# Reordering the start and the last pair of three attentions in an eight-core kernel

### What does this kernel compute?

```python
query = _split_heads(q @ Wq + bq)      # 256 rows
key_ = _split_heads(k @ Wk + bk)       # 512 context rows
value = _split_heads(v @ Wv + bv)
scores = jnp.einsum('bhqd,bhkd->bhqk', query, key_) * scale
scores = jnp.where(mask == 0, NEG_INF, scores)
attn = jax.nn.softmax(scores, axis=-1)
ctx = jnp.einsum('bhqk,bhkd->bhqd', attn, value)
...
return ctx @ Wo + bo
```

### What does the change do?

In the narrow attentions: leading units 2 and 3 both go ahead of the shifts of pair 0, and unit 2 ahead of the `keep_warm` matmuls or of the V piece that stood before it; the second V piece goes behind the shifts. ACT takes the second V piece out after its first copy of `qs` instead of ahead of it. Where nothing stands beside, the keep-warm matmuls here become 4 (they were 2 and 3, and 2 more in layer 3). The identity matmuls for mask or bias become one of 512 columns per block and term instead of two of 256, and for the first two blocks they are put ahead of the waits for K and for `qs`. In the last pair the four blocks go first half of head 14, first half of head 15, second half of 14, second half of 15, and the last group's values wait for 30 exponentials (30 of 32) instead of 31 before they start.

```diff
@@ -332,6 +332,12 @@
     def dve_blocks(self, i):
         return sum(self.on_dve(k) for k in range(i))
 
+    def block(self, i):
+
+        if i >= 4 * (HP - 1):
+            return 2 * (HP - 1) + i % 2, i % 4 // 2
+        return i // 2, i % 2
+
     def project(self, pe):
         c, s = self.core, self.s
         pe.wait_ge(*self.norm.s["xT_cp"].at(QC))
@@ -416,21 +422,33 @@
             ins = pe.matmul(c.ps[2 * (u % 2) + k][:, :], c.qz[r, i, q * P:q * P + P], self.k16[r, :], start=True, stop=True)
         ins.then_inc(s["s1"].sem, 1)
 
-    def scores(self, pe, n, hf):
-
-        c, s = self.core, self.s
-        i, h, bank, R = 2 * n + hf, head_at(n), c.ps[4 + hf], self.rows
+    def extras(self, i):
+
+        c, hf = self.core, self.block(i)[1]
+        if self.on_dve(i):
+            return []
+        kc = slice(2 * hf, 2 * hf + 2)
+        return [c.mcol[:, kc, :]] if self.masked else [c.fcol[:, m, kc, :] for m in range(3)] if self.biased else []
+
+    def add_extras(self, pe, i):
+
+        for m, e in enumerate(self.extras(i)):
+            pe.matmul(self.core.ps[4 + i % 2][:, :], self.core.identb[:, :], e, start=(m == 0), stop=False, skip_group_check=True)
+
+    def scores(self, pe, i, added=False):
+
+        c, s, R = self.core, self.s, self.rows
+        n, hf = self.block(i)
         if i >= 2 and self.on_dve(i - 2):
             wait(pe, s["biased"], self.dve_blocks(i - 1))
         else:
             wait(pe, s["exped"], i - 1)
+        if not added:
+            self.add_extras(pe, i)
         for k in range(2):
-            kc, o = 2 * hf + k, bank[:, k * S:k * S + S]
-            extra = [c.mcol[:, kc, :]] if self.masked and not self.on_dve(i) else \
-                [c.fcol[:, m, kc, :] for m in range(3)] if self.biased and not self.on_dve(i) else []
-            for m, e in enumerate(extra):
-                pe.matmul(o, c.identb[:, :], e, start=(m == 0), stop=False)
-            ins = pe.matmul(o, c.ks[0:R, h, kc * P:kc * P + P], c.qs[0:R, n, :], start=not extra, stop=True)
+            kc = 2 * hf + k
+            ins = pe.matmul(c.ps[4 + i % 2][:, k * S:k * S + S], c.ks[0:R, head_at(n), kc * P:kc * P + P], c.qs[0:R, n, :],
+                            start=not self.extras(i), stop=True, skip_group_check=True)
         ins.then_inc(s["s2"].sem, 1)
 
     def value_bank(self, g):
@@ -442,7 +460,7 @@
         c, s = self.core, self.s
         if kc == 0:
 
-            pe.wait_ge(*s["exped"].at(8 * g + 7))
+            pe.wait_ge(*s["exped"].at(8 * g + (7 if g < GROUPS - 1 else 6)))
             if g < GROUPS - 1:
                 wait(pe, s["u_cp"], g)
         if kc == KC // 2:
@@ -464,12 +482,16 @@
     def before_scores(self, pe):
 
         c, s = self.core, self.s
-        for signal in self.late_waits:
-            pe.wait_ge(*signal)
         pe.wait_ge(*self.kv.s["ks_in"].at(16 * PARTS))
         pe.wait_ge(*c.shift_rows.at(16))
         if self.layer == 1:
             pe.wait_ge(*self.kv.s["km_in"].at(16))
+
+    def before_extras(self, pe):
+
+        c = self.core
+        for signal in self.late_waits:
+            pe.wait_ge(*signal)
         if self.masked:
             pe.wait_ge(*c.mcol_done.at(2))
         if self.biased:
@@ -478,11 +500,15 @@
     def pair_scores(self, pe, b):
 
         s = self.s
+        if b == 0:
+            for i in range(2):
+                self.add_extras(pe, i)
+            self.before_scores(pe)
         pe.wait_ge(*s["slots_cp"].at(b + 1))
         if 2 * b == GROUP:
             pe.wait_ge(*self.kv.s["ks_rest"].at(16 * PARTS))
-        self.scores(pe, 2 * b, 0)
-        self.scores(pe, 2 * b, 1)
+        self.scores(pe, 4 * b, added=b == 0)
+        self.scores(pe, 4 * b + 1, added=b == 0)
 
     def tensor(self, pe, project_values=None, beside=None):
         c, s, lead = self.core, self.s, self.lead
@@ -496,25 +522,21 @@
         pe.wait_ge(*c.picks.at(PART_SLOTS))
         self.slots(pe, 0)
         pe.wait_ge(*s["q_p0"].at(2))
+        self.leading(pe, 2)
         if beside is None:
-            keep_warm(c, pe, c.ps[6], 2)
+            keep_warm(c, pe, c.ps[6], 4)
         else:
             beside(pe, 0)
-        self.leading(pe, 2)
-        if beside is None:
-            keep_warm(c, pe, c.ps[6], 3)
-        else:
+        self.leading(pe, 3)
+        self.shifts(pe, 0)
+        if beside is not None:
             beside(pe, 1)
-        self.shifts(pe, 0)
-        self.leading(pe, 3)
-        if self.biased:
-            keep_warm(c, pe, c.ps[6], 2)
         for u in range(4, 2 * lead):
             keep_warm(c, pe, c.ps[6], 3)
             self.leading(pe, u)
         if self.masked:
             keep_warm(c, pe, c.ps[6], 3)
-        self.before_scores(pe)
+        self.before_extras(pe)
         self.pair_scores(pe, 0)
         self.slots(pe, 1)
         for b in range(HP):
@@ -528,8 +550,8 @@
                 self.turn_back(pe, 1)
             if b + 1 < HP:
                 self.shifts(pe, b + 1)
-            self.scores(pe, 2 * b + 1, 0)
-            self.scores(pe, 2 * b + 1, 1)
+            self.scores(pe, 4 * b + 2)
+            self.scores(pe, 4 * b + 3)
             if more:
                 self.leading(pe, 2 * (b + lead) + 1)
             self.values_at(pe, b, 1)
@@ -561,7 +583,7 @@
             ins = pe.transpose(self.turned(g, q), c.uT[g][:, q * P:q * P + P], c.ident[:, :])
         ins.then_inc(s["u_tr"].sem, 1)
 
-    def scalar(self, act):
+    def scalar(self, act, beside=None):
         c, s = self.core, self.s
 
         def slots_out(b):
@@ -569,11 +591,11 @@
             act.activation(c.qs[0:MASK_ROW, 2 * b:2 * b + 2, :], c.ps[7][0:MASK_ROW, :].rearrange("p (h q) -> p h q", h=2),
                            ACT.Copy).then_inc(s["slots_cp"].sem, 1)
 
-        def exponentials(n):
-            for hf in range(2):
-                i = 2 * n + hf
+        def exponentials(first):
+            for i in (first, first + 1):
+                n, hf = self.block(i)
                 g = n // GROUP
-                if hf == 0 and n % GROUP == 0:
+                if i % (2 * GROUP) == 0:
 
                     wait(act, s["pv"], g - 1)
                 if self.on_dve(i):
@@ -582,7 +604,7 @@
                     scores = c.sc[before % 2][:, :, :]
                 else:
                     act.wait_ge(*s["s2"].at(i + 1))
-                    scores = c.ps[4 + hf][:, :].rearrange("p (k q) -> p k q", k=2)
+                    scores = c.ps[4 + i % 2][:, :].rearrange("p (k q) -> p k q", k=2)
                 act.activation(c.pT[g % 2][:, n % GROUP, 2 * hf:2 * hf + 2, :], scores, ACT.Exp).then_inc(s["exped"].sem, 1)
 
         def values_out(g):
@@ -591,11 +613,13 @@
         if self.layer == 1:
             act.wait_ge(*c.ones_row.at(1))
         slots_out(0)
+        if beside is not None:
+            beside(act)
         for b in range(HP):
-            exponentials(2 * b)
+            exponentials(4 * b)
             if b + 1 < HP:
                 slots_out(b + 1)
-            exponentials(2 * b + 1)
+            exponentials(4 * b + 2)
             g, late = divmod(b - 2, 2)
             if late == 1 and 0 <= g < GROUPS - 2:
                 values_out(g)
@@ -630,13 +654,13 @@
                                          c.mx[:, q, n:n + 1]).then_inc(s["maxed"].sem, 1)
 
         def add_bias(i):
-            hf, n = i % 2, self.dve_blocks(i)
+            hf, n = self.block(i)[1], self.dve_blocks(i)
             dve.wait_ge(*s["s2"].at(i + 1))
 
             before = [k for k in range(i) if self.on_dve(k)]
             if n >= 2:
                 dve.wait_ge(*s["exped"].at(before[-2] + 1))
-            dve.tensor_tensor(c.sc[n % 2][:, :, :], c.ps[4 + hf][:, :].rearrange("p (k q) -> p k q", k=2),
+            dve.tensor_tensor(c.sc[n % 2][:, :, :], c.ps[4 + i % 2][:, :].rearrange("p (k q) -> p k q", k=2),
                               (c.mcol if self.masked else c.fhigh)[:, 2 * hf:2 * hf + 2, :], ALU.add).then_inc(s["biased"].sem, 1)
 
         if self.masked:
@@ -1933,8 +1957,8 @@
                 n2.scalar(act)
                 kv3.scalar_v(act)
                 at1.project_scalar(act)
-                kv2.scalar_v(act, (2, 3))
-                at1.scalar(act)
+                kv2.scalar_v(act, (2,))
+                at1.scalar(act, beside=lambda eng: kv2.scalar_v(eng, (3,)))
                 fetch_table(c, act, ACT.Silu)
                 kv2.scalar_v(act, (4, 5))
                 n3.scalar(act)
```

### Where does the old version spend its time?

The page is one execution under the profiler, slowest core; times in us unless marked ns, Lnnn a source line. Parts: engine busy times, 40 slices in busy tenths (PEclk is TensorE's granted clock), DMA queues, the critical chain, the costliest instruction groups (busy, mean ns, idle before and its releaser), DMA issues.

```text
span 347.2 us, 6382 instructions; the slowest of 8 cores (344.7 to 347.2 us)
## 1 busy us (share of the span) xinstructions
PE 318.2 (92%) x2377; PEld 193.4 (56%) x2377; DVE 211.0 (61%) x583; ACT 169.3 (49%) x350; POOL 79.0 (23%) x139
## 2 busy tenths in 40 slices
PE   7889989999979998999998899999899989999885
PEld 3335534336623435989964455656689825555363
DVE  3997663883378843745444668886422358996443
ACT  3227883453358855433354744442445235666260
POOL 4211111056121010300010575660480030000000
PEclk9999999999999999999999999999999989999999
DMA  7689993005992028000069000000700000000000
GB/s 171 127 176 339 346 293 103 3 2 114 194 298 107 2 57 158 0 3 0 0 160 324 2 2 2 0 2 0 222 1 2 1 0 2 2 0 3 0 2 15
DMA packets 10690, 28.08 MB, mean 81 GB/s; under 512 B 1627, under 2 KB 5284, under 8 KB 10276
## 3 DMA queue, kind: packets, MB, share of 16 engines
q1 hardware_dynamic: 10228, 26.83, 28.4%
q10 hardware_dynamic: 432, 0.85, 1.0%
HBM read 26.18 MB, written 1.44 MB: 80 GB/s over the span
## 4 chain that ended last, share of the span: by engine, by line
PE 61%; DVE 16%; issue 9%; ACT 6%; POOL 3%; POOLq 0%; DVEq 0%; ACTq 0%
PE ps L865 12%; PE ps L880 8%; PE ps L433 4%; PE ps L451 4%; PE ps L1236 3%; DVE junk L629 3%; PE ps L432 3%; PE ps L1253 3%; PE ps L114 3%; PE ps L416 3%; DVE sc L639 2%; ACT pbuf L586 2%; PE ps L391 2%; PE ps L1231 1%; PE ps L1290 1%
## 5 line engine op out<-in xcount | busy, mean ns | idle before, releaser
L629 DVE CUSTOM_DVE_ANT_0 junk<-ps,masks 128x512 bf16<-128x512 f32 x64 | 41.2, 687 | 9.7 <-PE ps L416 9.5
L865 PE MATMUL ps<-xn,weights_a 128*128 128x256 f32 x192 | 44.5, 381 | 0.8 <-ACT xn L199 0.5
L586 ACT ACTIVATE pbuf<-ps 128x512 f32<-128x512 f32 x64 | 35.5, 594 | 16.4 <-PE ps L433 16.1
L865 PEld LDWEIGHTS ps<-xn,weights_a 128*128 128x128 f32 x192 | 35.3, 190 | 5.3 <-ACT xn L199 0.6
L114 PE MATMUL ps<-identb 128*128 128x512 bf16 x126 | 35.5, 404 | 2.5 <-DVE ps L1960 2.5
L433 PE MATMUL ps<-qs,ks 98*128 98x256 bf16 (+1 forms) x192 | 35.0, 274 | 1.2 <-ACT qs L569 0.6
L451 PE MATMUL ps<-pbuf,vs 128*9 128x256 f32 x384 | 27.9, 381 | 1.9 <-ACT pbuf L586 1.3
L1395 DVE TENSOR_REDUCE mx<-ps 128x1 f32<-128x512 f32 x32 | 20.5, 683 | 14.1 <-PE ps L1204 14.1
L1349 ACT ACTIVATE pbuf<-ps 128x512 f32<-128x512 f32 x32 | 17.4, 595 | 23.1 <-PE ps L1236 23.1
L899 ACT ACTIVATE pbuf<-ps,cols 128x256 f32<-128x256 f32 x32 | 15.1, 474 | 25.3 <-PE ps L865 24.2
L915 DVE SCALAR_TENSOR_TENSOR xs<-ps,gate_we,xs 128x128 f32<-128x128 f32 x32 | 9.9, 347 | 24.8 <-PE ps L880 24.5
(11 more groups left out here) (249 smaller groups left out, 570.6 us busy)
## 6 DMA issues: line engine op xcount, KB each, us to landing
weights_a<-in_ffn_w SPq DMA_DIRECT2D x8, 512.0 KB, 11.4
weights_a<-in_ffn_w SPq DMA_DIRECT2D x2, 2048.0 KB, 13.4
ks<-k_slots SPq DMA_DIRECT2D x9, 384.0 KB, 8.0
wide<-in_wide_w SPq DMA_DIRECT2D x1, 2048.0 KB, 20.7
weights_b<-in_ffn_w SPq DMA_DIRECT2D x4, 512.0 KB, 23.3
weights_a<-in_ffn_w1a SPq DMA_DIRECT2D x4, 512.0 KB, 9.5
weights_a<-in_ffn_w1b SPq DMA_DIRECT2D x4, 512.0 KB, 11.4
k_slots<-kparts SPq DMA_DIRECT2D x9, 128.0 KB, 2.3
```

What stands on the lines that cost most here:

```text
L586: act.activation(c.pT[g % 2][:, n % GROUP, 2 * hf:2 * hf + 2, :], scores, ACT.Exp).then_inc(s["exped"].sem, 1)
L629: dve.tensor_tensor_reduce(c.junk[:, k, :], c.ps[2 * (u % 2) + k][:, :], other[q], 1.0, -3.4e38, ALU.add, ALU.max, c.mx[:, q, n:n + 1]).th ...
L865: ins = pe.matmul(c.ps[i % 4][:, g * S:g * S + S], w[:, e, f * P:f * P + P], c.xnT[:, :], start=True, stop=True)
```

### How long did it take before?

| | before |
|---|---|
| time, median of 3 runs | 349.23 us (349.21 to 349.45) |
| time of the profiled execution | 349.16 us |
| span of its slowest core (core 0) | 347.2 us |
| spans of the other seven cores | 344.7 to 345.7 us |
| mean granted TensorE clock, core 0 / core 7 / others | 0.995 / 0.999 / 1.000 |
| busy on core 0: PE, DVE, ACT, POOL | 92%, 61%, 49%, 23% |
| chain that ended last, by engine | PE 61%, DVE 16%, issue 9%, ACT 6%, POOL 3% |

### Did it help?

Change in run time: -0.97%.

The kernel with the change takes 346.2 us (median of 4 runs, 345.51 to 382.15) beside 349.34 us (349.21 to 349.58) for the kernel before. The ratio is 0.9903, 95% interval 0.9885 to 0.9921, which is 3.4 us of 349.34, from 2.8 to 4.0. The other three runs of the change took 345.51, 345.58 and 346.83 us.

A forecast was written before the change was run, and what follows sets the result against it. Each attention's start was taken as a chain through DVE's maxima, POOL's parts, shifts, ACT's `qs` copy and first scores. Savings 0.7 + 0.9 + 0.2 + 0.35 + 0.35 = 2.5 us gave 346.7 us, range 345.4 to 348.3.

The forecast's parts named there:

- Layer 1's start: Start of layer 1's attention: DVE's 1.39 us idle and the `qs` wait go, but only 0.7 us comes through.
- Layer 3's start: Start of layer 3's attention: fewer keep-warm matmuls and bias sums ahead of the `qs` wait save an estimated 0.9 us.
- the saving of the clock: Layer 3's start on core 0: 1.5 us saved if the low clock goes, 0.6 us if it stays.
- Layer 0's start: Start of layer 0's attention: four units follow and DVE never starves for long, so 0.2 us.
- The last pair: End of attention: last values start one exponential earlier; 0.35 us each in layers 3 and 0, nothing in layer 1.
- The merged identity matmuls: Identity matmuls for mask or bias: merged ones have the same columns, so they save nothing.
- The other side: Low clock hits several attention starts on the critical core, 1 to 2 us each: about 350.3 us; chance of slower 0.05.
- no transfer ends later: All the savings: none overlaps a transfer that ends later, as far as the windows show.

### Why was the prediction right, and where it was not?

The change made the kernel faster by 3.4 us (ratio 0.9903, 0.9885 to 0.9921); 2.5 us had been forecast, 346.7 us against a median of 346.2 us, within the range. The main cause of the outcome is the new start of layer 1's attention: that part alone shortened it from 37.81 to 36.56 us, 1.25 of the 2.82 us that the three attentions lost on undisturbed cores (those whose clock stayed full and whose loads had landed).

**Layer 1's start: the waits that go were named rightly, what comes through was mis-sized.** The forecast said that DVE's idle time before units 2 and 3 (0.57 + 0.82 us) and the wait for `qs` go away, but that only 0.7 us comes through, since the second V piece, 1.1 us of matmul, now stands between the shifts and the scores. It measured 1.25 us. The step that failed is the one from the first scores to the rest. The V piece ran while ACT copied `qs`, so that the first scores came 1.10 us earlier; the first exponential came only 0.83 us earlier, since ACT first copied that V piece out. But the next pair of heads does not depend on the first exponential; its `qs` needs the maxima of its own two units. These ended 1.56 us earlier (1.39 us of it idle time), the second copy of `qs` came 1.27 us earlier, and the rest of the attention 1.24 us. That the shifts must come forward with the maxima was shown by splitting the part: with the units alone ahead of the V pieces the attention took 37.92 us, longer than before, and DVE's time was lost in a single wait of 2.26 us; with the second V piece alone put behind the shifts, and its copy behind the first copy of `qs`, it took 36.89 us, although the first exponential came 1.06 us earlier there. The Trainium skill, page PSUM — Partial Sum Buffer, section Engine vs sequencer instructions, says that matmuls start and complete in program order; by that rule, the shifts cannot pass a V piece that stands ahead of them. The trace of the kernel with the units alone ahead agrees: the shifts, whose inputs POOL had ready at 97.87 us (97.66 + 0.21), began at 99.60 us, behind the V piece of 98.54 us.

**Layer 3's start: 0.9 us forecast, 0.65 us measured, and the saving of the clock was no saving.** The term was set between 0.6 us, if the low clock stays on the critical core, and 1.5 us, if it goes. On undisturbed cores the attention without its last pair fell by 0.65 us (0.91 less the 0.26 us of the last pair). The forecast named fewer keep-warm matmuls and early sums as causes, and did not see that neither works alone: with the order and count of matmuls changed alone the attention stayed at 45.38 us, with the sums alone changed it took 45.20 us. Before the change PE did unit 3 and two keep-warm matmuls while it waited for `qs`, and then the sums; both changes are needed to do the sums in the wait. DVE's idle time before unit 3, 1.05 us on core 0 at the low clock, was 0.08 us on core 2 at the full clock, so that nothing was to be won from DVE there. The low clock did leave core 0, whose layer 3 went from 46.84 to 44.46 us. But in the profiled run after, it was core 4 that had a granted clock of 0.62 from 292 to 296 us and lost 1.27 us in layer 3. In the other two runs after, too, the slowest core was one whose mean granted clock was 0.995. The low clock moved to another core, and that core set the time, so this half of the term was wrong as a reason.

**Layer 0's start, forecast 0.2 us: right.** With the new order and count of matmuls alone the attention took 46.57 us instead of 46.78 us, the 0.21 us by which unit 3's maxima had come late.

**The last pair, forecast 0.35 us each in layers 0 and 3 and nothing in layer 1: right mechanism, somewhat too large.** The new order of the last pair's blocks, with the last values' earlier start, alone brought 0.26 us each in layers 0 and 3 and 0.04 us in layer 1.

**The merged identity matmuls, forecast nothing: missed, but small.** The forecast put them at nothing, as they have the same columns. With them and the early sums alone, layer 0 took 46.64 us, 0.14 us less, and its second to sixth `qs` copies came 0.02, 0.05, 0.08, 0.11 and 0.13 us earlier. The early sums touch only the first two blocks of scores, so the growth of 0.03 us from pair to pair belongs to the halved number of identity matmuls; the two were not run apart.

**The other side, 350.3 us, if the low clock falls on more than one start of the critical core:** it did not come. In the three attentions of the profiled run after, granted clocks below the full one were on core 4 (layer 3) and on core 7 (layer 0, a length of 46.89 us), against core 0 alone before; no core paid twice. But the forecast also said that no transfer ends later than the work that was shortened, and on core 4 layer 0's first scores waited for K's load (0.32 us); its layer 0 took 47.42 us where the others' median was 46.16 us.

**What the sum left out** is the slowest core's distance from the median, 1.9 us before and 0.9 to 2.3 us after. It makes the difference between 2.8 us, which the parts explain, and the measured 3.4 us. With an interval of 2.8 to 4.0 us and so few runs it stays open whether the change has any part in it.

That the forecast's 2.5 us came so near is in part luck: by layers it had 0.55, 0.7 and 1.25 us for layers 0, 1 and 3, and 0.62, 1.29 and 0.91 us were measured, so that a forecast too large in layer 3 made up for more than half of one too small in layer 1.

### What carries over to other kernels?

Where a stream in fixed order starts a pipeline, put first what feeds the engine that paces the following steps, and let by-work (here a projection for a later layer, and its copy) fill the wait of another engine's copy; a wait that ends last for the first result need not be the one that paces the rest. Look for pairs of edits that need one another: work can be pulled into a wait only if what filled that wait goes. And measure by the length of a stage on cores that nothing disturbed: it resolved about 0.03 us here, where the kernel's time varied by more than 1 us between runs.

### What did the runs show of the hardware?

Core 0 had a granted clock of 0.57 from 284 to 288 us of the profiled run before, while core 1, with the same program and the same work in the stretches before (2.04 against 2.05 us busy of the 3 us from 281 to 284 us), held 1.00. After the change it was another core, later in the same layer. In these traces the core that is hit is not a property of the program alone. What it costs stands in the chain of waits of the kernel before, core 0, as three keep-warm matmuls of 512 columns in a row, at the full clock and then at the low one:

```profile
...
279.37 0.65 PE ps L114 x3
...
284.40 1.31 PE ps L114 x3
...
```

These are the levels 2.4 and 1.2 GHz. The Trainium skill, page TensorE: Matmul & The Clock Gate, section "Wait — 56ns, not 53.3ns?", gives 426.7 ns from start to start at 512 columns when cold and 215.7 ns when warm; the trace agrees with 1.31 / 3 = 0.44 us and 0.65 / 3 = 0.22 us.

The first scores of layer 0 wait for K's landing on some cores only. Timeline of the kernel after, core 4:

```profile
...
22.94 0.61 PE L450 MATMUL ps<-qs,ks 98*128 98x256 bf16 x4 [0.32 <-DMA ks<-k_slots]
...
```

The K load landed 0.32 us after PE was ready, and the first exponential came 0.49 us later after Q's eviction than on the cores without this wait. The attention was 47.42 us on this core instead of 46.16 us. Most of the rest of these 1.26 us is a second wait of PE, 0.71 us, which ends at 30.10 us ahead of the third pair's scores. The program waits there for the rest of K; the profile does not name what ended the wait, so this cause is not shown.
